# No dummy matmuls at TensorE's head, query weights split earlier, one gate projection moved between the last passes

## What was changed

The 27 dummy matmuls ahead of TensorE's first job go, with their wait for `ones`. The first gate projection moves from behind passes 14 and 15 to between passes 12, 13 and 14, 15; the turned queries of unit 1 and the turned keys (1, 2) move from there to behind passes 14 and 15. The second gate projection moves ahead of the two `qb` jobs, and the four passes of unit 1 are two behind each of the last two gates. ScalarE rounds the query weights after job ("kv", 2, 1) and not after ("ka", 0, 1), and VectorE makes their rest after the maximum of pass 3 and not of pass 4. The rounding of the third and fourth query blocks still stands behind ("ka", 1, 2) and ("gate", 1).

```diff
--- before.py
+++ after.py
@@ -50,7 +50,6 @@
 RING = 4
 FRONT_RING = 4
 LEAD = 4
-WARM_UP = 27
 
 
 ROUND = 2
@@ -111,15 +110,15 @@
     between = [[("kv", 2, 1)], turned_keys(0, 1) + [("kv", 3, 0)],
                turned_keys(1, 0) + [("kv", 3, 1)], turned_keys(0, 2) + [("q", 1)],
                turned_keys(1, 1) + [("q", 2)], turned_keys(0, 3) + [("q", 3)],
-               turned_queries(1) + turned_keys(1, 2), [("gate", 0)] + turned_keys(1, 3)]
+               [("gate", 0)], turned_queries(1) + turned_keys(1, 2) + turned_keys(1, 3)]
     jobs = [("kv", 0, 0), ("q", 0), ("kv", 0, 1), ("kv", 1, 0)] + turned_queries(0) + [("kv", 1, 1)]
     jobs += turned_keys(0, 0) + [("kv", 2, 0)]
     for k in range(PASSES // 2):
         jobs += [("max", 0, 2 * k), ("max", 0, 2 * k + 1)] + between[k]
 
-    jobs += [("qb", 0, hd) for hd in range(2)]
-    for k in range(1, UNITS):
-        jobs += [("gate", k)] + [("max", 1, j) for j in range(LEAD * (k - 1) // (UNITS - 1), LEAD * k // (UNITS - 1))]
+    jobs += [("gate", 1)] + [("qb", 0, hd) for hd in range(2)]
+    for k in range(2, UNITS):
+        jobs += [("gate", k)] + [("max", 1, j) for j in (2 * k - 4, 2 * k - 3)]
     return jobs
 
 
@@ -752,10 +751,6 @@
                         mm.then_inc(down_ready, 1)
 
 
-            pe.wait_ge(ones_set, 1)
-            for _ in range(WARM_UP):
-                nc.tensor.matmul(pairs[0:D, 1, 0, 0:D], ones[:, :], ones[:, :], start=True, stop=True)
-
 
             for job in FRONT:
                 if job[0] == "kv":
@@ -1084,7 +1079,7 @@
             round_part(("x", 0))
             rounds = {("kv", 0, 1): [lambda: round_q(0)], ("kv", 1, 0): [lambda: round_k(0)],
                       ("ka", 0, 0): [lambda: round_part(("x", 3))], ("kv", 2, 0): [lambda: round_k(1)],
-                      ("ka", 0, 1): [lambda: round_part(("wq",))],
+                      ("kv", 2, 1): [lambda: round_part(("wq",))],
                       ("ka", 1, 0): [lambda: round_k(2)], ("ka", 0, 2): [lambda: round_part(("wgate",)), lambda: round_k(3)],
                       ("ka", 1, 1): [lambda: round_q(1)],
                       ("ka", 1, 2): [lambda: round_q(2)], ("gate", 1): [lambda: round_q(3)]}
@@ -1680,7 +1675,7 @@
             rotate_k(1)
             for j in range(PASSES):
                 reduce_max(0, j)
-                if j == 4:
+                if j == 3:
                     split_part(("wq",))
             final_max(0)
             add_pairs(0)
```

## The computation

```python
qg = x @ Wq                      # 8 query heads of 64, and 512 gate columns
q, gate = qg[..., :512], qg[..., 512:]
k, v = x @ Wk, x @ Wv            # 2 key heads of 64
q, k = rope(q), rope(k)          # on the first 16 of 64 dimensions
attn = softmax(q @ k.T / 8)      # 4 query heads share one key head
out = (attn @ v) * silu(gate)
x = layernorm(x + out @ Wo)
h = bitlinear(x, w_fc) + g * (x @ v_lr.T @ fast_b.T @ u.T)
x = layernorm(x + bitlinear(relu(h)**2, w_proj))
```

## Baseline

| | before |
|---|---|
| median of 2 timed runs | 252.12 us (245.48 and 258.75) |
| profiled execution | 242.29 us, span 240.5 us on its slowest core, 239.2 to 240.5 over the cores |
| TensorE (PE) busy | 228.7 us, 95% of the span |
| VectorE (DVE), ScalarE (ACT), GpSimd (POOL) busy | 182.5, 157.6, 146.5 us |
| chain that ended last | PE 73%, DVE 16%, DMA 4%, ACT 2% |

### One profiled run, no edit

The page is one execution under the profiler, slowest core; times in us unless marked ns, Lnnn a source line. Parts: engine busy times, 40 slices in busy tenths (PEclk is TensorE's granted clock), DMA queues, the critical chain, the costliest instruction groups (busy, mean ns, idle before and its releaser), DMA issues.

```text
span 240.5 us, 3627 instructions; the slowest of 8 cores (239.2 to 240.5 us)
## 1 busy us (share of the span) xinstructions
PE 228.7 (95%) x1224; PEld 143.9 (60%) x1224; DVE 182.5 (76%) x303; ACT 157.6 (66%) x283; POOL 146.5 (61%) x128
## 2 busy tenths in 40 slices
PE   8888898999999999999999999999999999999990
PEld 8767787874654454444454445554556555399980
DVE  1167888847996678899989987877759399578595
ACT  0585656689677877798868786767586366375250
POOL 6006487726757844689972869989666886333220
PEclk9999999999999999999999999999999999999997
DMA  6890000043000000003000020000200000000001
GB/s 177 193 312 31 0 0 4 1 109 104 0 1 0 3 0 1 0 3 87 0 0 1 3 89 0 0 3 0 87 0 3 0 0 3 0 4 0 0 25 65
DMA packets 6083, 7.86 MB, mean 33 GB/s; under 512 B 704, under 2 KB 4432, under 8 KB 6064
## 3 DMA queue, kind: packets, MB, share of 16 engines
q1 hardware_dynamic: 5392, 7.03, 10.2%
q10 hardware_dynamic: 672, 0.59, 1.1%
HBM read 7.10 MB, written 0.52 MB: 32 GB/s over the span
## 4 chain that ended last, share of the span: by engine, by line
PE 73%; DVE 16%; DMA 4%; ACT 2%; issue 2%; SPq 1%; POOL 0%; ACTq 0%; DVEq 0%
PE ob L610 22%; PE pairs L597 14%; PE pairs L598 12%; PE pairs L567 5%; DVE maxp L1482 5%; DMA xT_sb<-in_xT 4%; PE pairs L445 3%; PE pairs L733 2%; PE ob L445 2%; PE pairs L748 2%; PE pairs L561 2%; DVE sums_probs L1517 2%; PE side L704 1%; PE side L620 1%; DVE qa L1599 1%
## 5 line engine op out<-in xcount | busy, mean ns | idle before, releaser
L974 ACT ACTIVATE sums_probs<-pairs 128x512 f32<-128x512 f32 (+1 forms) x96 | 67.6, 739 | 37.9 <-PE pairs L598 37.6
L1225 POOL TENSOR_TENSOR sums_probs<-sums_probs 128x512 f32<-128x512 f32 x52 | 68.2, 1312 | 26.8 <-ACT sums_probs L974 25.4
L1517 DVE TENSOR_REDUCE sums_probs<-sums_probs 128x512 f32<-128x1536 f32 (+1 forms) x32 | 58.8, 1838 | 11.6 <-ACT sums_probs L974 7.8
L610 PE MATMUL ob<-sums_probs,v_sb 128*64 128x512 f32 x256 | 61.8, 604 | 0.0
L597 PE MATMUL pairs<-qa,ka 128*128 128x512 f32 x128 | 54.6, 427 | 0.4 <-ACT sums_probs L974 0.2
L598 PE MATMUL pairs<-qb,kb 65*128 65x512 f32 x128 | 50.7, 396 | 0.0
L1489 DVE CUSTOM_DVE_ANT_0 absd<-pairs,absd 128x512 f32<-128x512 f32 x48 | 31.3, 687 | 19.5 <-ACT absd L947 19.5
L597 PEld LDWEIGHTS pairs<-qa,ka 128*128 128x128 f32 x128 | 24.2, 189 | 31.6 <-issue 24.6
L610 PEld LDWEIGHTS ob<-sums_probs,v_sb 128*64 128x64 f32 x256 | 15.6, 136 | 27.4 <-issue 23.3
L598 PEld LDWEIGHTS pairs<-qb,kb 65*128 65x128 f32 x128 | 24.3, 190 | 4.0
L947 ACT ACTIVATE absd<-pairs 128x512 f32<-128x512 f32 x48 | 26.1, 599 | 0.0
(11 more groups left out here) (230 smaller groups left out, 399.5 us busy)
## 6 DMA issues: line engine op xcount, KB each, us to landing
xT_sb<-in_xT SPq DMA_DIRECT2D x3, 512.0 KB, 10.9
w_nat<-in_w_fc SPq DMA_DIRECT2D x2, 512.0 KB, 5.0
w_nat<-in_w_proj SPq DMA_DIRECT2D x2, 512.0 KB, 3.4
xT_sb<-in_xT SPq DMA_DIRECT2D x2, 256.0 KB, 6.2
wqg_sb<-in_wq SPq DMA_DIRECT2D x2, 256.0 KB, 8.6
wqg_sb<-in_wq SPq DMA_DIRECT2D x1, 512.0 KB, 9.9
wo_sb<-in_wo SPq DMA_DIRECT2D x1, 512.0 KB, 10.1
xT_sb<-in_x SPq DMA_DIRECT2D x2, 256.0 KB, 4.5
```

Source lines behind the costliest of these rows:

```text
L610: mm = nc.tensor.matmul(ob[hd * D:(hd + 1) * D, :], v_sb[:, t, kv * D:(kv + 1) * D], probs(n)[:, hd * CHUNK:(hd + 1) * CHUNK], start=(t == ...
L974: nc.scalar.activation(probs(n)[:, i * width * CHUNK:(i + 1) * width * CHUNK], source, ACT.Exp, scale=float(D) ** -0.5).then_inc(probs_rea ...
L1225: nc.gpsimd.tensor_tensor(total, total, part, ALU.add).then_inc(sum_a, 1)
L1517: nc.vector.tensor_reduce(sums_probs[:, SUM_SLOTS[k % 2], CHUNK:2 * CHUNK], parts, AX_X, ALU.add).then_inc(sum_b, 2)
```

## A guess before measuring

The prediction took TensorE, busy in nearly every slice from about 50 us, as the bound, so the front part decides. 242.29 + 0.5 (head) + 2.7 (later first exponential, 0.7 won inside) = 245.5 us, range 241.5 to 249.

## On the chip

The edit cost 3.2% of the run time.

| | before | after |
|---|---|---|
| all executions | 10, median 258.51 us (242.42 to 270.86) | 11, median 251.82 us (249.9 to 253.86) |
| profiled execution | 242.29 us, span 240.5 us | 251.78 us, span 250.0 us |
| spans by core | 239.2 to 240.5 us | 243.9 to 250.0 us |

The change made the kernel slower: 1.0321 times the time of before, 95% interval 1.0246 to 1.0395.

A forecast was written before the change was run, and what follows sets the result against it.

The forecast's parts named there:

- The wait: ScalarE at the rounding of the fourth query block, moved from 47.80 to about 49.5 us: first exponential at about 55, 2.7 us lost.
- the wait at the first gate: TensorE at the first gate projection, ready at about 38.4 us, waits 2 us for GpSimd's split of the gate weights.
- a microsecond lost or won before the first scores is carried to the end: From about 50 us TensorE is busy in nearly every slice, so time lost or won earlier reaches the end unchanged.
- The head: Start of TensorE's work without dummy matmuls: first projection goes from 1.99 to about 4 us, mostly absorbed, cost about 0.5 us.
- The earlier split of the query weights: VectorE's split one place earlier uses its idle 0.7 us and ends the 0.88 us wait at 30.17: 0.7 us won.
- The sum: Whole kernel: 242.29 + 0.5 + 2.7 = 245.5 us, 1.3% slower, with the 0.7 won already inside the 2.7.

## Looking back

### Why the prediction was right in the wait and wrong in its size

The main cause of the slowdown: ScalarE, which works in program order, stood for 2.8 us at the rounding of the fourth query block. Behind that rounding stood the copies of qb, an operand of the first scores, and the absolute values of the passes of unit 1, which TensorE needed next. TensorE then stood for 3 us, and its clock fell to half. With that one rounding moved behind the passes of unit 1, and everything else as changed, the time from the start of the fifth projection (the fifth block of projection matmuls on TensorE, behind the arrival of the first data) to the end went from 231.4 to 224.4 us (medians of the eight cores), which is that of before, and the kernel took 0.9987 times the time of before (0.9854 to 1.012).

- **The wait: right, in mechanism and size.** The forecast was that keys (1, 2), turned only behind passes 14 and 15, hold back the rounding of the third query block; GpSimd then comes late to the fourth, and ScalarE waits with the copies of qb behind it, for 2.7 us net. On core 0 the rounding of the third block was forecast for about 45 us and stood at 44.67, that of the fourth for about 49.5 and stood at 49.51; the first exponential was forecast for about 55 and stood at 55.09, against 52.29 before. An agreement to a tenth is partly luck, as the wait at the first gate was forecast at 2 us and took 1.55. With TensorE's idle time filled by dummy matmuls and ScalarE's wait left, the time from the fifth projection's start was 227.1 us, against 224.4 with the rounding moved: 2.7 us for this wait.
- **The step that failed: "a microsecond lost or won before the first scores is carried to the end".** It took the wait to cost its own length and put the clock behind it at nothing, without a reason. But the 3.05 us in which TensorE stood brought the granted clock from 1.00 to 0.50, the 1.2 GHz level, on core 4 before the wait was over, on core 0 about 2 us after work had begun again. On core 4 the clock was 0.63 from 54 to 58 us, 0.50 from 58 to 66 and 0.67 from 66 to 70, and TensorE did 12 to 17 instructions in 4 us where it had done 21 or 22. Filling 2.5 us of the idle time kept the clock at 1.00 from 48 to 72 us on all cores and gave 4.2 us back (231.4 to 227.1), with ScalarE's wait unchanged at 2.76 us. The unseen term was larger than the seen one. The section on oscillation of the clock in the Trainium skill, "TensorE: Matmul & The Clock Gate", says that a wait for data between groups of matmuls can throttle the array again so that the next group starts cold; the trace agrees, with 0.50 behind the 3.05 us.
- **The cores: a spread that the forecast did not have.** The first scores stood 38.4 to 40.2 us behind the fifth projection's start on all cores, but the low clock behind them lasted some 3.4 us on core 0 (span 243.9 us) and some 13.6 us on cores 2 and 4 (spans 247.3 and 250.0 us). From the first scores to the end it was 189.6 us on core 0 and 193.1 to 193.6 on cores 1 to 4, against 188.6 to 189.0 before. The time is that of the slowest core, so the long case decides. Core 0 alone, 240.5 us before and 243.9 after, shows little more than a third of the 9.5 us between the two slowest cores.
- **The head: right that little hangs on it, its 0.5 us not shown.** Without the 27 dummy matmuls the first projection took 3.75 us for 1.99, about the 4 that were forecast. No run shows the 0.5 us charged for it: with the dummies alone removed the kernel took 243.74 us beside 243.84 to 246.52 us of before, and where the data came in time the fifth projection started at 14.86 to 15.86 us, against 14.90 to 15.93 with them. One execution leaves about a microsecond open. Putting the dummies back into the changed kernel gave 251.43 and 252.36 us, so the loss does not come from there. On single cores it can be more: in the profile after the change core 4 started the fifth projection 2.25 us later than before, its second projection, started late for want of its weights, taking 3.78 us for 1.99; that is part of the 250.0 us of this core.
- **The earlier split of the query weights: the wait went, the 0.7 us won are not shown.** The 0.88 us wait before the pass pair at 30.17 us is gone. With the wait of ScalarE removed, the first scores came 0.4 us sooner than before (35.3 against 35.7 us behind the fifth projection's start), and the end came no sooner. The split alone was not tried, nor where the 0.4 us went.
- **The sum.** 242.29 + 0.5 + 2.7 = 245.5 us lacked the clock's 4.2 us. With it the forecast would have been 249.7 us, slower by 3.1%; measured was a ratio of 1.0321. That these agree so closely is partly luck, since no run shows the 0.5 us.

### What to carry to other kernels

When a change opens a wait of some microseconds on TensorE, cost the clock too: look for the granted clock behind the wait, and count instructions per microsecond there, since busy time stays full at half speed. An operation that waits for a slow engine belongs, in an in-order engine's program, behind everything that the critical engine needs sooner; when jobs of a shared list change places, look at what is hung on each job. If a wait can't be removed, dummy matmuls in a free bank can keep the clock: 20 of them, 2.54 us of work in a wait of 3 us, gave 4.2 us back here.

### What was not expected of the hardware

- The fall can come late, and it lasted. On core 0 TensorE began again at 53.29 us, at full speed, and the matmuls slowed only about 2 us later (the second of each pair of score matmuls from 0.40 to 0.63 us). On core 4 the clock stayed at 0.50 for some 13.6 us, although TensorE was busy 4.00 of every 4.00 us from 58 us on.
- A shorter wait was followed by a fall on some cores. TensorE waits 1.53 to 1.56 us for GpSimd at the first gate in all four kernels with the new order. Behind that wait the clock stood at 0.50 for some 3.4 us on 7 of their 32 cores and stayed at 1.00 on the others; the waits of 2.9 to 3.1 us at the passes of unit 1 were followed by a fall on all 16 cores that had them. Why only some cores fall behind the shorter wait is open.
- At the head the profile's granted clock reads 1.00 from 0 to 10 us, but the same eight records took 3.75 us for 1.99, and the second projection 1.89 to 3.78 us by core. The records of work, not the granted clock, show the lower level there. The section "What's actually happening" of the Trainium skill, "TensorE: Matmul & The Clock Gate", calls the throttled state the default, which activity releases; the durations agree, the granted clock of that stretch does not.
